# Two chained cross-attentions on one core: the transposed context built by VectorE from a permuted load instead of by TensorE

## The edit

For contexts 1 to 7 the context is also loaded a second time, into `ctx_q`, with 32 features and blocks of 32 positions laid out so that a transpose within 32x32 blocks on VectorE gives the chunk of the turned context in `cT_raw`. ScalarE makes the hi part from `cT_raw` in steps 10 to 12 instead of from PSUM in steps 9 to 11; the lo part is made by Pool instead of VectorE. The twelve transposes per context on TensorE, and their turns of the `ps_t` banks, are gone (context 0 keeps them). The second load is issued in two parts, behind the row loads of groups 0 and 1. For groups 0, 1 and 2 Pool's multiplication by the row of inverted sums comes behind its split of the tail. `c_both` and `pT` are stored with one less slot, their hi and lo parts interleaved as before.

```diff
+    FLIP_STEPS = [9, 10, 11]
-    CTX_T_STEPS = [9, 10, 11]
+    CTX_T_STEPS = [10, 11, 12]
+    CTX_Q_PARTS = {0: (0, 1), 1: (2, 3)}
+    LATE_NORMS = (0, 1, 2)
...
-        if b < B - 1 and s in CTX_T_STEPS:
-            TURNS.append(("ctx", b + 1, CTX_T_STEPS.index(s)))
...
 @block_.sync
+            def load_ctx_q(b, parts):
+                blocks, rest = (S - FULL * P) // 32, TAIL % 32
+                for i in parts:
+                    part, col = slice(32 * i, 32 * (i + 1)), slice(32 * i, 32 * (i + 1))
+                    for r4 in range(4):
+                        at = 32 * FULL * r4
+                        sp.dma_start(ctx_q[part, r4:4 * FULL:4, :],
+                                     ctx_in[b, at:at + 32 * FULL, col].rearrange("(a j) c -> a j c", j=FULL))\
+                            .then_inc(ctx_q_loaded, 16)
+                    sp.dma_start(ctx_q[part, 4 * FULL:4 * FULL + blocks, :],
+                                 ctx_in[b, FULL * P:FULL * P + 32 * blocks, col]
+                                 .rearrange("(r a) c -> a r c", a=32)).then_inc(ctx_q_loaded, 16)
+                    sp.dma_start(ctx_q[32 * i:32 * i + rest, 4 * FULL + blocks, :],
+                                 ctx_in[b, S - rest:S, col]).then_inc(ctx_q_loaded, 16)
...
+                    if g in CTX_Q_PARTS and b < B - 1:
+                        if b > 0:
+                            sp.wait_ge(ctx_flipped, NC * b)
+                        load_ctx_q(b + 1, CTX_Q_PARTS[g])
...
 @block_.gpsimd
-                    if s in EVAC and b + EVAC[s][1] >= 0:
+                    if s in EVAC and b + EVAC[s][1] >= 0 and EVAC[s][0] not in LATE_NORMS:
                         norm_group(b + EVAC[s][1], EVAC[s][0])
...
                     if (b, s) in NUMBER:
                         split_tail(NUMBER[b, s])
+                    if s in EVAC and EVAC[s][0] in LATE_NORMS:
+                        norm_group(b + EVAC[s][1], EVAC[s][0])
+                    if s in CTX_T_STEPS and b < B - 1:
+                        ct = CTX_T_STEPS.index(s)
+                        c0, w = CHUNKS[ct]
+                        pool.wait_ge(ctxT_hi, n(b + 1, NC, ct))
+                        pool.tensor_tensor(cT_lo[(b + 1) % 2][:, c0:c0 + w], cT_raw[:, ct % 2, 0:w],
+                                           cT_hi[(b + 1) % 2][:, c0:c0 + w].bitcast(F32),
+                                           ALU.subtract).then_inc(ctxT_lo, 1)
...
 @block_.scalar
-                                act.wait_ge(ctx_turned, n(b + 1, NC, ct))
+                                act.wait_ge(ctx_flipped, NC * b + ct + 1)
...
-                                act.activation(cT_hi[(b + 1) % 2][:, c0:c0 + w],
-                                               ps_t[:, turn_bank("ctx", b + 1, ct), 0:w], ACT.Copy)\
+                                act.activation(cT_hi[(b + 1) % 2][:, c0:c0 + w], cT_raw[:, ct % 2, 0:w], ACT.Copy)\
...
 @block_.vector
-                    if s in CTX_T_STEPS and b < B - 1:
-                        ct = CTX_T_STEPS.index(s)
-                        c0, w = CHUNKS[ct]
-                        dve.wait_ge(ctxT_hi, n(b + 1, NC, ct))
-                        lo_part(cT_lo[(b + 1) % 2][:, c0:c0 + w], ps_t[:, turn_bank("ctx", b + 1, ct), 0:w],
-                                cT_hi[(b + 1) % 2][:, c0:c0 + w], ctxT_lo)
+                    if s in FLIP_STEPS and b < B - 1:
+                        ct = FLIP_STEPS.index(s)
+                        r0, r1 = CHUNKS[ct][0] // 32, -(-(CHUNKS[ct][0] + CHUNKS[ct][1]) // 32)
+                        dve.wait_ge(ctx_q_loaded, 16 * 24 * (b + 1))
+                        if b > 0 or ct == NC - 1:
+                            dve.wait_ge(ctxT_lo, n(b + 1, NC, 0) if ct == NC - 1 else n(b, NC, ct))
+                        dve.transpose(cT_raw[:, ct % 2, 0:32 * (r1 - r0)],
+                                      ctx_q[:, r0:r1, :].rearrange("p r c -> p (r c)")).then_inc(ctx_flipped, 1)
...
 @block_.tensor
-                    if s in CTX_T_STEPS and b < B - 1:
-                        c = CTX_T_STEPS.index(s)
-                        if c == 0:
-                            pe.wait_ge(ctx_loaded, 64 * (b + 2))
-                        wait_turn_bank("ctx", b + 1, c)
-                        turn_ctx(ps_t[:, turn_bank("ctx", b + 1, c)], c).then_inc(ctx_turned, 1)
```

More of the change, by code:

```diff
@@ L43, in bass_two_cross_attentions, with his, los @@
     UNITS = 3 * FULL + 1
+    def his(j0, nj):
+        return slice(2 * j0, 2 * (j0 + nj) - 1, 2)
+    def los(j0, nj):
+        return slice(2 * j0 + 1, 2 * (j0 + nj), 2)
     def rows(item):
@@ L176, in bass_two_cross_attentions @@
         ctx_raw = sb("ctx_raw", [P, SLOTS, D])
-        c_both = [sb(f"c_both{i}", [P, SLOTS, 2, D], F32R) for i in range(2)]
+        c_both = [sb(f"c_both{i}", [P, 2 * FULL + 1, D], F32R) for i in range(2)]
         cT_hi = [sb(f"cT_hi{i}", [P, S], F32R) for i in range(2)]
         cT_lo = [sb(f"cT_lo{i}", [P, S], F32R) for i in range(2)]
+        NR = -(-S // 32)
+        ctx_q = sb("ctx_q", [P, NR, 32])
+        cT_raw = sb("cT_raw", [P, 2, 512])
         tail_a = sb("tail_a", [P, D])
@@ L207, in bass_two_cross_attentions @@
         wv_sb, wo_sb = staging([("wv_sb", [P, H * DH]), ("wo_sb", [P, HP, D])])
-        pT_late = sb("pT_late", [P, SLOTS, 2, Q], F32R)
+        pT_late = sb("pT_late", [P, 2 * FULL + 1, Q], F32R)
         wq_sb, wk_sb, x_sq, x_rows, xn_rows, wqT, wkT = staging(
@@ L211, in bass_two_cross_attentions @@
              ("x_rows", [P, B, D]), ("xn_rows", [P, B, D]), ("wqT", [P, HP * D]), ("wkT", [P, HP * D])])
-        pT = [sb(f"pT{i}", [P, SLOTS, 2, GW[i]], F32R) for i in range(2)]
+        pT = [sb(f"pT{i}", [P, 2 * FULL + 1, GW[i]], F32R) for i in range(2)]
         def ps(name, banks):
@@ L286, in bass_two_cross_attentions @@
         ctx_turned = sem("ctx_turned")
+        ctx_q_cleared = sem("ctx_q_cleared")
+        ctx_q_loaded = sem("ctx_q_loaded")
+        ctx_flipped = sem("ctx_flipped")
         ctxT_hi = sem("ctxT_hi")
@@ L346, in _ @@
                 if b < B - 1:
-                    sp.wait_ge(ctx_turned, n(b, NC, NC - 1))
+                    if b == 0:
+                        sp.wait_ge(ctx_turned, NC)
+                        sp.wait_ge(ctx_q_cleared, 1)
                     sp.wait_ge(ctx_lo_done, n(b, len(CTX_SPLIT), len(CTX_SPLIT) - 1))
@@ L386, in _ @@
             pool.memset(ones[:, :], 1.0).then_inc(consts_begun, 1)
+            pool.memset(ctx_q[:, NR - 1, :], 0.0).then_inc(ctx_q_cleared, 1)
             pool.wait_ge(consts_begun, 6)
@@ L402, in split_ctx @@
                 pool.wait_ge(ctx_hi_done, n(b, len(CTX_SPLIT), part))
-                pool.tensor_tensor(c_both[b % 2][:, lo:top, 1, :], ctx_raw[:, lo:top, :],
-                                   c_both[b % 2][:, lo:top, 0, :].bitcast(F32),
+                pool.tensor_tensor(c_both[b % 2][:, los(lo, top - lo), :], ctx_raw[:, lo:top, :],
+                                   c_both[b % 2][:, his(lo, top - lo), :].bitcast(F32),
                                    ALU.subtract).then_inc(ctx_lo_done, 1)
@@ L417, in stack_tail @@
                 pool.wait_ge(tail_masked, n(b, 2, 1))
-                pool.tensor_tensor(c_both[b % 2][:, FULL, 0, :], tail_a[:, :], tail_b[:, :], ALU.add)\
+                pool.tensor_tensor(c_both[b % 2][:, 2 * FULL, :], tail_a[:, :], tail_b[:, :], ALU.add)\
                     .then_inc(stack_steps, 1)
@@ L527, in ctx_hi @@
                 top = min(hi, FULL)
-                act.activation(c_both[b % 2][:, lo:top, 0, :], ctx_raw[:, lo:top, :], ACT.Copy)\
+                act.activation(c_both[b % 2][:, his(lo, top - lo), :], ctx_raw[:, lo:top, :], ACT.Copy)\
                     .then_inc(ctx_hi_done, 1)
@@ L538, in turned_chunk_hi @@
                         act.wait_ge(pv_done, block(bb - 1, LATE))
-                    dst = pT_late[:, j0:j0 + nj, 0, 0:m]
+                    dst = pT_late[:, his(j0, nj), 0:m]
                 else:
@@ L544, in turned_chunk_hi @@
                         act.wait_ge(pv_done, block(b2, g2))
-                    dst = pT[grp % 2][:, j0:j0 + nj, 0, col:col + m]
+                    dst = pT[grp % 2][:, his(j0, nj), col:col + m]
                 act.activation(dst, ps_t[:, turn_bank("item", g, c), 0:nj * m]
@@ L713, in turned_chunk_lo @@
                 if item == LATE:
-                    dst, hi = [pT_late[:, j0:j0 + nj, a, 0:m] for a in (1, 0)]
+                    dst, hi = [pT_late[:, part(j0, nj), 0:m] for part in (los, his)]
                 else:
                     grp, col = group_of(item), group_col(item)
-                    dst, hi = [pT[grp % 2][:, j0:j0 + nj, a, col:col + m] for a in (1, 0)]
+                    dst, hi = [pT[grp % 2][:, part(j0, nj), col:col + m] for part in (los, his)]
                 lo_part(dst, ps_t[:, turn_bank("item", g, c), 0:nj * m].rearrange("p (j m) -> p j m", m=m),
@@ L926, in wait_turn_bank @@
                     what, at, c = TURNS[k]
[L927 to L930, removed]
```

(13 more changed lines are left out.)

## The computation

```python
def layer0(x, ctx, wq, wk, wv, wo, norm_w):      # x (8,100,128), ctx (8,1444,128), 16 heads of 64
    var = jnp.mean(jnp.square(x), axis=-1, keepdims=True)
    normed = x * jax.lax.rsqrt(var + 1e-6) * norm_w
    q, k, v = split_heads(normed @ wq), split_heads(ctx @ wk), split_heads(ctx @ wv)
    attn = jax.nn.softmax(jnp.einsum('bhqd,bhkd->bhqk', q, k), axis=-1)
    return x + merge_heads(jnp.einsum('bhqk,bhkd->bhqd', attn, v)) @ wo

def layer1(x1, ctx):                             # one head, no projections
    w = jax.nn.softmax(jnp.einsum('brd,bfd->brf', x1, ctx), axis=-1)
    return x1 + jnp.einsum('brf,bfd->brd', w, ctx)
```

## Baseline

| | |
|---|---|
| median of 3 runs | 693.33 us (693.3 to 693.69) |
| profiled execution | 693.43 us, its span 691.7 us |
| TensorE (PE) busy | 673.7 us, 97% |
| ScalarE (ACT) busy | 468.1 us, 68% |
| VectorE (DVE) busy | 465.6 us, 67% |
| Pool busy | 161.5 us, 23% |
| granted TensorE clock | 1.00 over the span |
| DMA | 16.50 MB in 25566 packets |

### One profiled run, no edit

How to read it: one execution, slowest core, us unless ns; L and a number is a source line. 1 busy time by engine, 2 the same in 40 slices (tenths; PEclk the granted TensorE clock), 3 DMA queues, 4 the chain that set the end, 5 groups by cost and what they waited for, 6 DMA issues and landing times.

```text
span 691.7 us, 13320 instructions
## 1 busy us (share of the span) xinstructions
PE 673.7 (97%) x4764; PEld 611.9 (88%) x4764; DVE 465.6 (67%) x994; ACT 468.1 (68%) x1168; POOL 161.5 (23%) x485
## 2 busy tenths in 40 slices
PE   5999999999999999999999999999999999999997
PEld 4788989998999889999899988999899988999896
DVE  3576765777667775677756776677756777576744
ACT  4776676677666766677666776667766677666753
POOL 2221124111331214221141213311133121412120
PEclk9999999999999999999999999999999999999999
DMA  5022112211122111312012110211012120211100
GB/s 190 1 54 16 9 12 54 15 10 9 15 54 16 9 8 18 59 9 16 2 23 53 15 10 15 53 16 9 8 15 54 16 13 4 21 10 9 16 12 7
DMA packets 25566, 16.50 MB, mean 24 GB/s; under 512 B 14334, under 2 KB 23838, under 8 KB 25502
## 3 DMA queue, kind: packets, MB, share of 16 engines
q1 hardware_dynamic: 25502, 15.66, 16.2%
HBM read 15.19 MB, written 0.46 MB: 23 GB/s over the span
## 4 chain that ended last, share of the span: by engine, by line
PE 90%; ACT 5%; DVE 2%; issue 1%; DMA 1%; POOL 0%; POOLq 0%; ACTq 0%
PE ps_o L969 28%; PE ps_t L945 19%; PE ps_s L917 10%; PE ps_s L921 10%; PE ps_s L918 10%; PE ps_m L991 4%; PE ps_m L866 3%; ACT probs L555 3%; PE ps_o L982 2%; PE ps_t L879 2%; PE ps_o L984 1%; DMA x_rows<-in_x_dram 1%; DVE part_max L699 1%; PE ps_m L1038 1%; ACT pT L546 1%
## 5 line engine op out<-in xcount | busy, mean ns | idle before, releaser
L546 ACT ACTIVATE pT<-ps_t 128x496 fp32r<-128x496 f32 (+1 forms) x312 | 182.7, 588 | 179.4 <-PE ps_t L945 177.2
L699 DVE TENSOR_REDUCE part_max<-ps_s 124x1 f32<-124x512 f32 (+2 forms) x336 | 209.4, 651 | 58.6 <-PE ps_s L921 57.5
L969 PE MATMUL ps_o<-pT,c_both 128*128 128x248 f32 (+2 forms) x1632 | 242.8, 291 | 0.6 <-DVE result L750 0.5
L685 DVE TENSOR_TENSOR pT<-ps_t,pT 128x496 fp32r<-128x496 f32 (+3 forms) x312 | 192.0, 623 | 69.6 <-ACT pT L546 67.8
L969 PEld LDWEIGHTS ps_o<-pT,c_both 128*128 128x128 f32 x1632 | 219.4, 189 | 3.7 <-DVE pT L685 2.6
L555 ACT ACTIVATE probs<-ps_s,neg_max 124x512 f32<-124x512 f32 (+2 forms) x336 | 219.4, 664 | 4.1 <-DVE neg_max L704 4.1
L945 PE MATMUL ps_t<-ident,probs 124*128 124x124 f32 (+2 forms) x1232 | 183.9, 267 | 3.9 <-DVE pT L685 1.9
L945 PEld LDWEIGHTS ps_t<-ident,probs 124*128 124x128 f32 (+2 forms) x1232 | 145.9, 140 | 43.9 <-ACT probs L555 10.3
L429 POOL CAST tails<-probs 124x36 fp32r<-124x36 f32 (+2 forms) x224 | 40.9, 215 | 489.1 <-ACT probs L555 489.1
L917 PE MATMUL ps_s<-cT_hi,q_hi 128*124 128x512 f32 (+3 forms) x312 | 143.4, 460 | 0.9 <-DVE q_lo L685 0.9
L921 PE MATMUL ps_s<-cT_hi,q_lo 128*124 128x512 f32 (+3 forms) x312 | 118.8, 381 | 0.0
(11 more groups left out here) (130 smaller groups left out, 488.7 us busy)
## 6 DMA issues: line engine op xcount, KB each, us to landing
ctx_raw<-in_ctx_dram SPq DMA_DIRECT2D x8, 704.0 KB
rinv_row<-denominator_rows SPq DMA_DIRECT2D x39, 124.0 KB, 3.7
rinv_row<-denominator_rows SPq DMA_DIRECT2D x8, 186.0 KB, 3.5
denominator_rows<-rinv SPq DMA_DIRECT2D x39, 1.0 KB
wq_sb<-in_L_xattn_wq_dram SPq DMA_DIRECT2D x2, 256.0 KB, 5.5
wk_sb<-in_L_xattn_wk_dram SPq DMA_DIRECT2D x2, 256.0 KB, 5.7
wv_sb<-in_L_xattn_wv_dram SPq DMA_DIRECT2D x1, 512.0 KB, 7.3
wo_sb<-in_L_xattn_wo_dram SPq DMA_DIRECT2D x1, 512.0 KB, 8.3
```

Of the source, the lines that this page charges most:

```text
L546: act.activation(dst, ps_t[:, turn_bank("item", g, c), 0:nj * m] .rearrange("p (j m) -> p j m", m=m), ACT.Copy).then_inc(turned_hi, 1)
L685: dve.tensor_tensor(dst, src, hi.bitcast(F32), ALU.subtract).then_inc(done, 1)
L699: mx = dve.tensor_reduce(part_max[0:m, k, c:c + 1], ps_s[0:m, score_bank(g, c), 0:CHUNKS[c][1]], AX.X, ALU.max)
L969: t = pe.matmul(ps_o[:, 0, 0:w], weights, moving, start=(i == 0), stop=(i == UNITS - 1))
```

## Forecast, written ahead of the run

The prediction took TensorE, 97% busy, as the bound: 693.3 us less 10.5 us for transposes gave 682.8 us, plus 0.7 us for small waits gave 683.5 us, between 680.5 and 688.5 us.

## Measured

The edit hardly moved the run time (-0.29%).

The changed kernel took 691.23 us (median of 8 runs, 690.64 to 691.64) against 693.18 us before in the same session (8 runs, 692.41 to 693.92): ratio 0.9971, 95% interval 0.9961 to 0.9982. It is faster by 2 us, where 10 were forecast.

A forecast was written before the change was run, and what follows sets the result against it.

The forecast's parts named there:

- 10.5 us for the 84 transposes of the context: TensorE's transposes between steps: 1.5 us saved per context, seven contexts, 10.5 us; 9.1 us from the rows alone.
- 0.7 us "for small waits": Allowance added to 682.8 us for small waits anywhere in the kernel, giving 683.5 us.
- TensorE's 97% over the whole span: TensorE, busy for 97% of the span, was taken to bound the kernel where the change acts.
- Pool's three subtractions: Per context on Pool, 1.29 us each, some 3.9 us, behind the tail's split; next turn of probabilities shouldn't wait.
- VectorE's load unchanged: VectorE gives up a 0.66 us subtraction and takes a transpose of as many elements; no change in load counted.
- The packets: Second load: 5776 packets of 128 B per context at 70 ns, 25 us in two parts of 13 us; some 36 us available.
- The way to the other side that I named: Packets cost 1.6 times as much, load takes 40 us, VectorE stands 4 us in step 9: 711 us; slower 0.09.
- row of inverted sums: Its stores and loads queue behind the second load by up to 13 us, about covered by two steps before use.
- the 86 us that I took: Length of a context, about 86 us, against which Pool's added 3.9 us was set.
- the row multiplication behind the tail's split: Pool's multiplication put behind the split: can save tenths only.

## Afterwards

### Why the prediction was wrong

The forecast was 683.5 us, between 680.5 and 688.5 us; measured were 691.23 us against 693.18 us.

**What was removed: right in kind, low in size.** I counted 10.5 us for the 84 transposes of the context from pieces of the chain; TensorE's busy time fell by 12.6 us, 0.15 us each. This error alone would have made the kernel faster than forecast.

**The step that failed: 0.7 us "for small waits".** The prediction took TensorE's 97% over the whole span as its bound in the steps of the change, and let every microsecond saved there reach the end. TensorE's idle time rose by 9.8 us. These new waits are the main cause of the measured outcome: in each pair of contexts TensorE did 3.70 us less work and the pair ended 0.36 us sooner. They have two parts, each shown by a run:

- *Step 13, the last of a context, 6.0 us.* The prediction asked of Pool's three subtractions only whether the turn of probabilities would wait for them, and was right that it wouldn't (0.2 us of waiting for the tails before and after). It overlooked the next instruction in Pool's order: `late_sum`, an addition for the second layer. VectorE's `result` needs it, and `result` frees the `ps_o` bank for the first product of step 13. That path already set step 13 before the change in three contexts (TensorE waited 0.17 us there, so it had no slack). The change put 1.06 us of Pool on it, and 0.55 us of ScalarE, whose third hi copy moved from step 11 to step 12; the prediction gave that move no price. Three waits of 0.17 us became 1.54 us, and in three contexts without one it became 0.6 us. With `late_sum` put ahead of the subtraction and nothing else changed the kernel took 686.14 us, 5.1 us less; the waits fell from 6.5 to 1.8 us, and what is left of them is 0.6 us in three contexts, behind ScalarE's copy. With transposes, copies and subtractions all one step earlier it took 686.65 us, with the waits in step 13 back at 0.17 us in three contexts and none in the others.
- *Step 12, 5.0 us.* In each step TensorE turns three chunks of probabilities. From the third of these turns in step 11 to the third in step 12 the kernel before spent 5.05 us, all of it work of TensorE; the kernel after spends 5.09 us, of which TensorE waits 0.83 us for a chain of ScalarE (exponentials, the hi copy, `o_norm`, `pT`) and VectorE's `pT`. The transposes of the context's third chunk hid this chain, and their removal brought nothing there. With ScalarE's hi copy in step 11 left out in contexts 1 to 6, on top of `late_sum` first, the stretch fell to 4.57 us and the kernel to 683.39 us, 3.0 us less by the ratios to before.

The balance closes: 12.6 us less work, 5.0 us and 6.0 us of new waits, about 1 us of waits before that are gone (0.22 us in context 0, 0.8 us of TensorE for a bank ahead of its own transposes), leaves 2.6 us; the spans differ by 2.8 us, the medians by 1.95 us (the profiled execution of the kernel after was the fastest of its eight).

**VectorE's load unchanged: right.** Its transpose takes 702 ns on 128x512 where its subtraction took 692 ns, and it is busy for 467.0 instead of 465.6 us.

**The packets: harmless, and over-priced.** I priced 5776 packets a context at 70 ns each, 25 us. With 336 more that the count left out the queue had 6112 more a context, and they took about 12 ns each of a DMA engine's time. The elapsed time was over-priced by less: one part was to last 13 us, and SyncE issued that of context 3 in 7.1 us (300.38 to 307.52 us), with the DMA engines idle again from 310 us. With the second load made for one context only the kernel took 691.24 us, the same. The way to the other side that I named, VectorE waiting for the load in step 9, didn't occur in any context; only with the transposes a step earlier did it wait, once, 2.6 us. Pool waited for no row of inverted sums either. A context takes 163.73 / 2 = 81.9 us rather than the 86 us that I took, which changes nothing here. As for the row multiplication behind the tail's split, the waits for the tails were 0.2 us before and after, so it moved nothing that the trace shows; nor did the new storage of `c_both` and `pT` (291 ns for a product of `ps_o` in the mean, before and after). No run takes either back alone.

**Which engine sets the pace.** The Trainium skill, Perfetto Trace Analysis, § Optimization Strategy, says that the most-contended engine can change over the time of a kernel, and that one looks for the gaps of the engine in question and for what releases it. The trace agrees: over 163 us TensorE is busy for 98%, and in two stretches of some 5 and 8 us the other engines set the pace. The Trainium skill, GPSIMD Engine Reference, § 3.1, has an fp32 `tensor_tensor` addition of 2048 elements on Pool at 1.96 times VectorE's time; here the subtraction of 128x512 took 1289 ns on Pool and, out of PSUM, 692 ns on VectorE, 1.86 times, so the trace agrees in size. It was the place of these 1.1 us in Pool's order that mattered, not their sum of 26 us.

### What to carry to other kernels

A busy share near 100% says that removing work from that engine can pay, not that it pays in the step at hand: follow the chain of waits across the one or two steps around the change, and compare its length without the removed work with what the next engine needs there (here 5.05 us of TensorE against 5.09 us over ScalarE and VectorE). When work moves to an idle engine, ask of every instruction behind it in that engine's order who waits for it, not only of the one you have in mind. A wait of 0.17 us that recurs is a warning: that chain has no slack, and what is put on it costs most of its length (here 1.61 us of new pieces turned a wait of 0.17 us into 1.54 us).

### What the runs showed of the hardware that I had not expected

The permuted load's small packets were cheap. The profile gives the time of the queue's packets as a share of 16 engines, 16.2% of 691.7 us before and 20.8% of 688.9 us after: (0.208 x 16 x 688.9 - 0.162 x 16 x 691.7) us / (68286 - 25502) = 500 us / 42784 = 11.7 ns of engine time for one more packet, against 70 ns in the mean of all packets before. The mean of a queue that mixes row stores, broadcasts and context loads was no price for these. Of the 42784, 7 x 5776 = 40432 are the pieces of 128 B; the others, 2352, are 14 for each of the 168 new transfers. The elapsed time followed SyncE's issuing more than this price: 7.1 us for the twelve transfers of one part.

VectorE's transpose of 128x512 fp32 in 32x32 blocks took 702 ns from SBUF to SBUF, against 692 ns for its subtraction of the same shape out of PSUM. The Trainium skill, VectorE: DVE Perf Modes, § The three transpose paths, says that VectorE transposes 32x32 blocks only and that TensorE does the full 128x128. TensorE's rows agree for its part, 128x128 in one instruction of 291 ns in the mean before the change; the changed kernel relies on the other part, as its load lays the 32x32 blocks out so that one transpose gives `cT_raw`, and no run here tries it without that layout.

The granted clock fell at the very end of one execution, with all work before it done at 1.00. In the profiled execution with transposes, copies and subtractions one step earlier, TensorE was busy for 0.62 and 0.45 us of the two microseconds from 676 us, then the granted clock went to 0.50 from 679 to 682 us, and the last products took 4.10 us in place of the 2.56 us that they took at a granted clock of 1.00. These 1.5 us are as much as some of the effects measured here; they show in the granted clock and in the length of the products, and in no wait.
